# V's low parts on VectorE, weight subtractions between sends, and dense units last in a two-layer graph attention kernel

## What was changed

VectorE makes the low part of V[1] as it made that of V[0]; GpSimd's subtraction and ScalarE's scaling for it go, and the factor of V[1] now carries the 2048 as V[0]'s did. VectorE adds the scaled low sums in `finish`; two GpSimd operations for this go. The epsilon of the variance is the bias of ScalarE's square root; GpSimd (for the last panel VectorE) also makes the sum for the Newton step. At panel 4 of layer 1 the sends go two at a time, each pair followed by one weight subtraction. In `UNITS`, -6 moves behind 16 and 17.

```diff
-UNITS = (0, 1, 2, 3, 4, 5, 6, 7, -1, 8, -2, 9, -3, 10, -4, 11, 12, 13, -5, 14, 15, -6, 16, 17, -7, -8)
+UNITS = (0, 1, 2, 3, 4, 5, 6, 7, -1, 8, -2, 9, -3, 10, -4, 11, 12, 13, -5, 14, 15, 16, 17, -6, -7, -8)
...
         def panel_moments(dve, v):
...
-            route_link(last)
-            nc.vector.tensor_scalar(var4, mean_var[:, :, 1], EPS, None, ALU.add).then_inc(stats_ready, 1)
+            last.then_inc(stats_ready, 1)
...
-            nc.scalar.activation(std4, var4, ACT.Sqrt).then_inc(root_done, 1)
+            if v == 0:
+                act.wait_ge(const_ready, 1)
+            nc.scalar.activation(std4, mean_var[:, :, 1], ACT.Sqrt, bias=eps1).then_inc(root_done, 1)
...
         def norm_factors(pool, v):
+            pool.wait_ge(stats_ready, v + 1)
+            nc.gpsimd.tensor_scalar(var4, mean_var[:, :, 1], 1.0, EPS, ALU.mult, ALU.add)
             pool.wait_ge(inv_ready, v + 1)
...
         def last_factors(dve):
             dve.wait_ge(root_done, PANELS)
+            nc.vector.scalar_tensor_tensor(var4, mean_var[:, :, 1], EPS, mean_var[:, :, 1], ALU.add, ALU.max)
...
-        def send(pool, v):
+        def send(pool, v, rows=range(2 * SUB)):
...
-            for n in range(2 * SUB):
+            for n in rows:
...
-                nc.vector.tensor_scalar(BD[:, 0, :], BD[:, 0, :], V_SCALE * LOW, None, ALU.mult)
-                nc.vector.tensor_scalar(BD[:, 1, :], BD[:, 1, :], V_SCALE, None, ALU.mult)
+                nc.vector.tensor_scalar(BD[:], BD[:], V_SCALE * LOW, None, ALU.mult)
...
             def finish(dve, w):
-                dve.wait_ge(summed_ready, w + 1)
+                wait_alone(dve, scaled_used, 4 * w + 6)
                 dve.wait_ge(summed_used, w + 1)
+                nc.vector.scalar_tensor_tensor(summed[:, :, 0:F + 1], summed[:, :, F + 1:VCOLS], 1.0 / LOW,
+                                               summed[:, :, 0:F + 1], ALU.mult, ALU.add).then_inc(lows_added, 1)
+                dve.wait_ge(lows_added, w + 1)
                 nc.vector.reciprocal(rden[:], summed[:, :, F]).then_inc(rden_ready, 1)
...
             def low_part(dve, c):
-                dve.wait_ge(v_high, 2 * c + 1)
-                nc.vector.scalar_tensor_tensor(V[0][:, SUB * c:SUB * c + SUB, F + 1:VCOLS],
-                                               V[0][:, SUB * c:SUB * c + SUB, 0:F + 1], -LOW, product[c % 2][0],
-                                               ALU.mult, ALU.add).then_inc(v_low[0], 1)
+                for m in range(2):
+                    dve.wait_ge(v_high, 2 * c + 1 + m)
+                    nc.vector.scalar_tensor_tensor(V[m][:, SUB * c:SUB * c + SUB, F + 1:VCOLS],
+                                                   V[m][:, SUB * c:SUB * c + SUB, 0:F + 1], -LOW, product[c % 2][m],
+                                                   ALU.mult, ALU.add).then_inc(v_low, 1)
...
-                        for low in v_low:
-                            pe.wait_ge(low, j + 1)
+                        pe.wait_ge(v_low, 2 * j + 2)
...
-                    act.wait_ge(v_rest, c + 1)
-                    nc.scalar.mul(V[1][:, SUB * c:SUB * c + SUB, F + 1:VCOLS], product[c % 2][1], LOW)\
-                        .then_inc(v_low[1], 1)
...
-                    wait_alone(pool, scaled_used, 4 * w + 6)
-                    lows = summed[:, :, F + 1:VCOLS]
-                    nc.gpsimd.tensor_scalar(lows, lows, 1.0 / LOW, 0.0, ALU.mult, ALU.add).then_inc(lows_scaled, 1)
-                    pool.wait_ge(lows_scaled, w + 1)
-                    nc.gpsimd.tensor_tensor(summed[:, :, 0:F + 1], summed[:, :, 0:F + 1], lows, ALU.add)\
-                        .then_inc(summed_ready, 1)
...
                 for c in range(PANELS):
-                    pool.wait_ge(v_high, 2 * c + 2)
-                    nc.gpsimd.tensor_tensor(product[c % 2][1], product[c % 2][1],
-                                            V[1][:, SUB * c:SUB * c + SUB, 0:F + 1], ALU.subtract).then_inc(v_rest, 1)
                     if layer == 0 and c:
...
-                        if w >= 3:
+                        if w >= 3 and w != 4:
                             send(pool, w - 3)
...
                         if w == 4:
                             pool.wait_ge(W1_loaded, 16 * 2)
                             for q in range(SUB):
+                                send(pool, w - 3, range(2 * q, 2 * q + 2))
                                 cols = slice(n * q, n * q + n)
                                 nc.gpsimd.tensor_tensor(flat(W1_in)[:, cols], flat(W1_in)[:, cols],
                                                         flat(W1_last)[:, cols], ALU.subtract).then_inc(W1_less, 1)
```

More of the change, by code:

```diff
@@ L332, in gnn_moe_kernel @@
         zeros = take_raw([ROW], F16, 2)
+        eps1 = take_raw([1])
         take_turned = carve(turned[:].bitcast(U8).rearrange("p a b -> p (a b)"))
@@ L997, in _ @@
                 if layer == 1:
-                    nc.vector.scalar_tensor_tensor(VF[:, 0, :], BD[:, 0, :], V_SCALE * LOW, rstd[:],
-                                                   ALU.mult, ALU.mult)
-                    nc.vector.scalar_tensor_tensor(VF[:, 1, :], BD[:, 1, :], V_SCALE, rstd[:], ALU.mult, ALU.mult)\
+                    nc.vector.scalar_tensor_tensor(VF, BD[:], V_SCALE * LOW, rstd[:].rearrange("p (o t) -> p o t", o=1)
+                                                   .to_broadcast((P, 2, TILES)), ALU.mult, ALU.mult)\
                         .then_inc(factors_ready, 1)
                     dve.wait_ge(factors_ready, 1)
-                nc.vector.tensor_scalar(BD[:, 0, :], BD[:, 0, :], V_SCALE * LOW, None, ALU.mult)
-                nc.vector.tensor_scalar(BD[:, 1, :], BD[:, 1, :], V_SCALE, None, ALU.mult)
+                nc.vector.tensor_scalar(BD[:], BD[:], V_SCALE * LOW, None, ALU.mult)
         def attention_stage(layer):
@@ L1012, in attention_stage @@
             v_high = stage_sem(L + "v_high")
-            v_rest = stage_sem(L + "v_rest")
-            v_low = [stage_sem(f"{L}v_low{m}") for m in range(2)]
+            v_low = stage_sem(L + "v_low")
             gates, gates_last = all_gates[layer], all_gates_last[layer]
@@ L1021, in attention_stage @@
             scaled_used = stage_sem(L + "scaled_used")
-            lows_scaled = stage_sem(L + "lows_scaled")
-            summed_ready = stage_sem(L + "summed_ready")
+            lows_added = stage_sem(L + "lows_added")
             rden_ready = stage_sem(L + "rden_ready")
@@ L1135, in products @@
                     if c >= 2:
-                        dve.wait_ge(v_low[m], c - 1)
+                        dve.wait_ge(v_low, 2 * c - 3 + m)
                     factor = (BD, VF1)[layer][:, m, SUB * c:SUB * c + SUB].rearrange("p (s o) -> p s o", o=1)\
@@ L1364, in high_parts @@
                     act.wait_ge(product_ready, 2 * c + 1 + m)
-                    nc.scalar.mul(V[m][:, SUB * c:SUB * c + SUB, 0:F + 1], product[c % 2][m], (1.0 / LOW, 1.0)[m])\
+                    nc.scalar.mul(V[m][:, SUB * c:SUB * c + SUB, 0:F + 1], product[c % 2][m], 1.0 / LOW)\
                         .then_inc(v_high, 1)
@@ L1390, in constants @@
                 nc.gpsimd.memset(zeros, 0.0)
+                nc.gpsimd.memset(eps1, EPS)
                 nc.gpsimd.memset(gate_row, 0.0)
@@ L1437, in _ @@
                         settle(act, 1, c // 2, range(half * (c % 2), half * (c % 2) + half))
-                for low in v_low:
-                    act.wait_ge(low, PANELS)
+                act.wait_ge(v_low, 2 * PANELS)
                 end_panel(act, 0, True)
@@ L1501, in _ @@
                             load_adj(pool, 1 + n // 4, n % 4, range(2 * (k % 2), 2 * (k % 2) + 2))
-                for low in v_low:
-                    pool.wait_ge(low, PANELS)
+                pool.wait_ge(v_low, 2 * PANELS)
                 if layer == 0:
```

## The computation

```python
def attention(h, adj, W, a, slope):          # both layers; layer 0 attends over node and adds h
    Wh = h @ W
    e = leaky_relu((Wh @ a1)[:, None] + (Wh @ a2)[None, :], slope)
    return softmax(where(adj, e, -inf), axis=1) @ Wh

def experts(x_flat):
    top, idx = top_k(x_flat @ Wg + bg + bias, 2)
    combine = (one_hot(idx, 8) * softmax(top)[..., None]).sum(axis=1)
    h = relu(einsum('td,edh->teh', x_flat, W1) + b1)
    y = einsum('teh,ehd->ted', h, W2) + b2
    return einsum('ted,te->td', y, combine)

x = x + gnn0(layernorm(x)); x = x + ffn(layernorm(x))
x = x + gnn1(layernorm(x)); x = x + experts(layernorm(x))
```

## The kernel as it stood

| | before |
|---|---|
| median of 3 runs, us | 719.33 (719.08 to 720.3) |
| the profiled execution, us | 719.95 |
| span of its trace, us | 717.6 |
| busy, us: TensorE matmul / VectorE / ScalarE / GpSimd | 619.5 / 582.1 / 464.8 / 340.8 |

### Profiler output for the unedited kernel

How to read it: one execution, slowest core, us unless ns; L and a number is a source line. 1 busy time by engine, 2 the same in 40 slices (tenths; PEclk the granted TensorE clock), 3 DMA queues, 4 the chain that set the end, 5 groups by cost and what they waited for, 6 DMA issues and landing times.

```text
span 717.6 us, 17380 instructions
## 1 busy us (share of the span) xinstructions
PE 619.5 (86%) x5932; PEld 531.2 (74%) x5932; DVE 582.1 (81%) x1415; ACT 464.8 (65%) x736; POOL 340.8 (47%) x451
## 2 busy tenths in 40 slices
PE   3527799999999999785889999989999989999980
PEld 3525688888888888683678888877888877788870
DVE  4859988998999888688998788786989997847494
ACT  2838897787887874357675755737687646665540
POOL 2314553553554511122352327475766726777772
PEclk9857999999999999997999999999999999999995
DMA  9984669779889730000031023012000115442345
GB/s 163 84 82 36 54 67 104 69 76 95 78 83 92 71 39 0 0 1 17 1 53 28 12 64 100 16 34 71 31 28 19 53 39 135 137 125 69 124 155 164
DMA packets 48946, 47.87 MB, mean 67 GB/s; under 512 B 7493, under 2 KB 42133, under 8 KB 48885
## 3 DMA queue, kind: packets, MB, share of 16 engines
q0 software_dynamic: 22464, 25.08, 30.8%
q1 hardware_dynamic: 25270, 20.44, 11.4%
q10 hardware_dynamic: 1152, 1.57, 0.8%
HBM read 84.74 MB, written 12.66 MB: 136 GB/s over the span
## 4 chain that ended last, share of the span: by engine, by line
PE 35%; DVE 8%; issue 4%; ACT 4%; POOL 1%; DMA 1%; POOLq 0%; DVEq 0%; ACTq 0%
PE PS L1286 21%; PE PS L1737 5%; PE PS L1711 5%; DVE work L245 2%; DVE work L1174 1%; ACT work L253 1%; DVE work L1140 1%; ACT work L1331 1%; DVE work L1193 1%; PE PS L1705 1%; POOL ys L1653 1%; PE PS L1680 1%; PE PS L1731 1%; PE PS L1313 1%; DVE X L1893 1%
## 5 line engine op out<-in xcount | busy, mean ns | idle before, releaser
L1286 PE MATMUL PS<-V,work 128*128 128x258 f16 x4048 | 458.7, 275 | 40.9 <-ACT V L1428 30.6
L1286 PEld LDWEIGHTS PS<-V,work 128*128 128x128 fp8e4 x4048 | 393.5, 98 | 103.7 <-issue 48.6
L253 ACT ACTIVATE work<-s_row,s_big 128x512 uint8<-128x512 f32 (+1 forms) x254 | 201.8, 864 | 60.7 <-DVE work L1174 55.4
L245 DVE TENSOR_SCALAR work<-s_row,neg_s 128x512 uint8<-128x512 f32 (+1 forms) x258 | 163.8, 637 | 1.5 <-ACT s_row L900 1.5
L1174 DVE TENSOR_TENSOR work<-mask,work 128x512 uint32<-128x512 uint32 x128 | 91.6, 716 | 50.1 <-PE PS L1286 32.7
L210 POOL DMA_DIRECT2D raw<-in_adj x128 | 70.6, 556 | 78.9 <-DVE turned L219 58.2
L1193 DVE TENSOR_TENSOR work<-mask,work 128x512 uint32<-128x512 uint32 x126 | 92.6, 735 | 0.1
L1484 POOL TENSOR_TENSOR work<-work 128x258 f32<-128x258 f32 x56 | 44.6, 806 | 69.2 <-ACT work L1331 69.2
L228 ACT ACTIVATE mask<-turned 128x2048 uint16 (+2 forms) x36 | 61.7, 1714 | 18.3 <-DVE turned L219 18.3
L1331 ACT ACTIVATE work<-PS,AC 128x258 f32<-128x258 f32 x128 | 51.9, 474 | 32.2 <-PE PS L1286 28.3
L574 POOL DMA_INDIRECT xs<-mask x56 | 58.0, 1036 | 27.9 <-issue 15.2
(11 more groups left out here) (216 smaller groups left out, 615.9 us busy)
## 6 DMA issues: line engine op xcount, KB each, us to landing
raw<-in_adj POOLq DMA_DIRECT2D x128, 128.0 KB, 6.6
mask<-xs SPq DMA_DIRECT2D x70, 64.5 KB, 2.0
s_row<-s_rows SPq DMA_DIRECT2D x14, 256.0 KB, 3.9
V<-ys SPq DMA_DIRECT2D x7, 512.0 KB, 4.5
X<-in_x SPq DMA_DIRECT2D x8, 256.0 KB, 4.9
mask<-in_L_ffn_W SPq DMA_DIRECT2D x2, 1024.0 KB
out_x<-X ACTq DMA_DIRECT2D x24, 64.0 KB
xs<-raw SPq DMA_DIRECT2D x2, 516.0 KB
```

The lines of the kernel that those rows point to most:

```text
L245: last = nc.vector.tensor_scalar(gate8[j % 2][:, :, s], s1_row[:, w % 2, :], neg_s2[:, SUB * j + s:SUB * j + s + 1], float(ONE_BYTE), ALU. ...
L253: last = nc.scalar.activation(gate8[j % 2][:, :, s], s1_row[:, w % 2, :], ACT.Relu, scale=BIG, bias=s2_big[:, SUB * j + s:SUB * j + s + 1])
L1286: last = nc.tensor.matmul(acc(ib, m), lhs[:, s, ib * P:ib * P + P], V[m][:, SUB * j + s, :], start=(j == 0 and s == 0), stop=(j == PANELS ...
```

## Measured

Run time stayed within half a per cent, down by 0.42%.

The changed kernel takes 716.9 us (median of 10 runs, 716.29 to 718.21) against 719.35 us before; the ratio is 0.9958, with a 95% interval of 0.9943 to 0.9973. The profiled execution has a span of 714.7 us against 717.6.

The account below looks back on a forecast made before the run. TensorE was taken to set the pace of most panels, GpSimd's send queue the end. Minus 3, plus 0.5, minus 2.5 and minus 0.5 summed to minus 5.5, so 713.8 us, range 709.5 to 717.5.

Parts of the forecast that it names:

- V's low parts: Layer 1's first panel: a visit of 4.70 us sheds 0.82 and takes on 0.56; with V arriving earlier, net minus 3 us.
- the terms for panels 4 to 6: Layer 1: minus 2.5 us at panel 4 and minus 0.5 us for shorter blocks at panels 5 and 6.
- V's earlier arrival: Layer 1: gives TensorE 2 us more, of which accumulator drain and the next gates on ScalarE take back about 1.
- half a microsecond more: Layer 0: every other visit has a transpose where the gate is held and grows by 0.56 us; counted plus 0.5.
- The sums of the low halves: In finish: VectorE's added sums, about 0.6 us a panel, replace two GpSimd operations that held it about as long: nothing.
- Panel 4: Layer 1: the 4.81 us addition goes, subtractions come singly, 1.2 us each against about 1.3 of slack a visit: minus 2.5.
- Panels 5 and 6: Layer 1: the shorter blocks there gain 0.5 us.
- The order of units: Experts' stage: GpSimd's send queue sets the end, so the order gives nothing and gains ahead pass through whole.
- The way to the other side: VectorE, full in first panels, takes 16 low parts at 0.6 us, plus 14 panels' sums, less 2.5: 727 us; slower 0.06.

## Afterwards

### Why the prediction was right, and where its terms were wrong

The forecast was 713.8 us, a gain of 5.5, with a range of 709.5 to 717.5; measured were 716.9 us, 2.45 below the median before (the ratio of 0.9958 makes it 3.0). Direction and range held, the range by 0.6 us. The gain came from the term that was forecast as the largest, V's low parts; the terms for panels 4 to 6, together minus 3.0, were not gained at all, and the sums that were set at nothing cost time. That the rest came out near nothing is partly luck: layer 0 gained 1.2 us that was not forecast, and panels 5 and 6 lost 1.95.

The main cause of the outcome: GpSimd's operations hold VectorE, and the change takes some of these holds away and makes others. Without the subtraction of V's low part, layer 1's first panel loses its holds and TensorE gains 2.29 us by the end of panel 2 (100.67 to 98.38 us; with that part alone put back, 100.67 again and 721.48 us in total). Without GpSimd's sums, layer 0's attention gains about 1.2 us (245.73 to 244.55; 246.18 with the sums alone put back), though the same sums cost more than that in layer 1. Against the gains, panels 5 and 6 of layer 1 became 1.95 us longer together, mainly because a longer run of subtractions holds VectorE there.

**V's low parts, forecast minus 3 in layer 1: right, minus 2.29.** The gate that took 1.39 us beside the subtraction took 0.56, the added low part took its place at about 0.6, and a visit went from 4.70 to 4.41 us. The forecast counted 2 us for that and 1 us net for V's earlier arrival. The second is not seen: VectorE begins the first panel's last visit 2.21 us sooner after the stage's start (33.67 us for 35.88), which is nearly all of the 2.29. In layer 0 half a microsecond more was forecast; with and without this part the stage took 244.45 and about 244.4 us, so nothing.

**The sums of the low halves, forecast nothing: wrong, a loss of about 1.6.** The step counted VectorE's added sum against the holds of two GpSimd operations. With the sums alone put back on GpSimd the kernel took 715.27 us instead of 716.9. In layer 1 the step left out what the sum, 0.67 us a panel, does in the panels in which weight subtractions hold VectorE: with the sums back, panel 4 fell from 34.30 to 31.51 us, both at a granted clock of 1.00, and panels 5 and 6 by 0.5 together. Of the 2.8 us in panel 4, 1.7 came as well when the sums stayed on VectorE and the subtractions started one send later; the other 1.1 were not separated. In layer 0 it left out that GpSimd also issues the loads of the mask behind those operations. VectorE's transposes waited 5.7 us for these loads before, 0.2 after, and 6.1 with the sums put back, where the stage was 1.6 to 1.9 us longer than in any kernel without them on GpSimd.

**Panel 4, forecast minus 2.5: nothing.** The panel went from 35.01 to 34.30 us, but TensorE's granted clock in it was 0.95 before and 1.00 after. In a kernel that differs from the changed one only in the order of units the clock fell there too, to 0.95, and the panel took 35.28 us, 0.27 more than before the change; TensorE's last long pause was the same with and without the fall, 2.16 and 2.17 us. The step that failed is that single subtractions of 1.2 us fit in VectorE's slack of 1.3 us a visit. They held four VectorE operations for 1.0 to 1.8 us more each, 5.8 us in all against 4.6 for the one operation that the block of four held before (VectorE's addition of the epsilon, 4.81 us less the 0.17 us that it takes alone in panel 7), and slack that one visit leaves is used up by the next hold. TensorE stood 3.35 us in three pauses instead of 3.17 in one. How many holds hurt depends on when the subtractions start: one send later, and the panel fell from 34.30 to 32.61 us and the kernel to 714.94. Nor did taking that addition away help: with the subtractions in one block, the next mask operation was held 5.24 us in its place, and at a granted clock of 0.95 the panel took 35.22 us.

**Panels 5 and 6, forecast minus 0.5: the wrong sign, plus 1.95.** The step took the held addition to be the cost. It was also what kept the third subtraction back. Before, the addition waited 2.15 us, ScalarE's square root waited for it, and the next high part of the weights, queued behind the root, came late, so the third subtraction held only a gate, 1.46 us for 0.51, and TensorE did not stop. With the addition gone, the high part came at once, three subtractions ran as one block of 3.39 us, and the mask operation was held 3.69. With the addition alone put back both panels returned to 31.1 us from 32.0; with the third subtraction alone moved they took 31.4.

The Trainium skill, page "SBUF — State Buffer", section "SBUF: two separate sides", states that VectorE and GpSimd share one port pair under an exclusive lock that is held for a whole instruction: by a GpSimd operation on one side, and on the other by a VectorE operation in a two-port mode, or by one with two SBUF inputs against a GpSimd operation that reads SBUF. This case's traces agree that the two exclude each other: a mask operation with two inputs took 0.68 us alone and 2.40 with a subtraction of 1.28 inside it. The record of that mask operation begins 0.56 us ahead of the subtraction's, so the records do not show which of two gets the pair.

**The order of units, forecast nothing: right.** GpSimd's 86 sends from the start of the experts' stage took 110.13 us before and 110.10 after, and the total was 716.9 us with either order.

**The way to the other side, 727 us, was added up wrongly.** Sixteen low parts at 0.6 us and 14 sums at about 0.6 us, less 2.5, are 15.5 us, which would make 735.

What stays open: from the trace's borders the change is worth 1.8 us, 0.7 of them in panel 4 with its clock, and 1.1 more come from the time ahead of layer 0's attention, which varies by 2.1 us between kernels that hardly differ there. Which part of that is the change was not separated. Why the clock fell in panel 4 in some traces and not in others is open too, and so is why V's low part put back costs 4.6 us in total, twice what its panels show.

### What to carry to other kernels

When a small operation shows an absurd duration, look for the engine that holds it: removing the small operation moves the hold to the next one that needs the same resource, and may release work that lengthens the hold. Price a change by which operations will meet, not by the durations alone, and follow what an earlier result sets going on the other engines. Spreading a block helps only where each piece falls into time in which the held engine waits anyway; moving the pieces by one step can be worth more than spreading them. Before a stage's time is put down to a change, compare the granted clock in it: here a fall of the clock made a panel 1.0 us longer and hid that the spread had gained nothing.

### What was not expected of the hardware

One GpSimd subtraction of 1.28 us lengthened a VectorE operation by up to 1.77 us, more than its own length: among four scalings of X one was held, and the group took 2.91 us for 1.14. GpSimd is slowed too: with the sums on VectorE, the two sends of panel 5 beside that sum and the scaling behind it took 1.37 and 1.68 us, and 1.06 and 0.97 with the sums on GpSimd. Four subtractions stayed at 4.94 us in a block whether a small or a large VectorE operation waited for them. In four of nine traces TensorE's granted clock fell to 1.2 GHz for a part of panel 4, behind a pause of 2.16 to 3.19 us, and in three others it stayed at 2.4 GHz behind a pause of 2.17 to 2.19.
